# Relational attention with a residual LayerNorm: part of the mask added by accumulating DMAs, and work moved between VectorE, ScalarE and GpSimd

**Trace summary.** The page is one execution under the profiler, slowest core; times in us unless marked ns, Lnnn a source line. Parts: engine busy times, 40 slices in busy tenths (PEclk is TensorE's granted clock), DMA queues, the critical chain, the costliest instruction groups (busy, mean ns, idle before and its releaser), DMA issues.

```text
span 726.8 us, 18542 instructions
## 1 busy us (share of the span) xinstructions
PE 698.7 (96%) x5416; PEld 667.3 (92%) x5416; DVE 609.0 (84%) x1572; ACT 529.4 (73%) x1018; POOL 456.4 (63%) x514
## 2 busy tenths in 40 slices
PE   7799999999999999999999999999999999999794
PEld 7699999999999999999999999999999999999794
DVE  4787898888879988798887998798897988898674
ACT  5577787777777777777777777776877777777663
POOL 2656567594864768557583666747667385766940
PEclk9999999999999999999999999999999999999998
DMA  5976658487675866659476595756757477585612
GB/s 134 292 224 181 173 179 227 154 225 202 181 205 172 236 189 194 186 164 258 162 220 182 161 257 155 227 184 184 229 159 221 148 224 202 178 215 146 177 41 88
DMA packets 149756, 136.99 MB, mean 188 GB/s; under 512 B 84160, under 2 KB 133312, under 8 KB 149696
## 3 DMA queue, kind: packets, MB, share of 16 engines
q1 hardware_dynamic: 148384, 136.35, 64.2%
q10 hardware_dynamic: 1312, 0.01, 0.1%
HBM read 100.67 MB, written 16.78 MB: 162 GB/s over the span
## 4 chain that ended last, share of the span: by engine, by line
PE 69%; DVE 15%; issue 9%; POOL 3%; ACT 2%; DVEq 1%; DMA 0%; SPq 0%; ACTq 0%; POOLq 0%
PE ps_o L863 37%; PE ps_scores L841 21%; PE ps_sT L826 5%; DVE pT_lo L611 4%; DVE probs L606 3%; PE ps_x L851 3%; PE ps_sT L827 3%; DVE ax_lo L620 2%; DVE newton L561 1%; DVE leaky L633 1%; POOL y L423 1%; DVE y L651 1%; ACT pT_hi L457 1%; POOL x_hi L415 1%; POOL bits L409 1%
## 5 line engine op out<-in xcount | busy, mean ns | idle before, releaser
L863 PE MATMUL ps_o<-x_hi,pT_hi 128*128 128x258 f32 x1024 | 299.1, 292 | 6.9 <-POOL x_lo L417 3.9
L863 PE MATMUL ps_o<-x_hi,pT_lo 128*128 128x258 f32 x1024 | 290.5, 284 | 0.0
L863 PE MATMUL ps_o<-x_lo,pT_hi 128*128 128x258 f32 x1024 | 289.6, 283 | 0.0
L409 POOL TENSOR_SCALAR bits<-adj_rows 128x1024 bf16<-128x1024 int32 x128 | 136.7, 1068 | 187.4 <-PE ps_sT L827 152.5
L492 ACT ACTIVATE leaky<-ps_scores,steep_c 128x256 f32<-128x256 f32 (+2 forms) x192 | 111.7, 584 | 165.1 <-PE ps_scores L841 162.6
L863 PEld LDWEIGHTS ps_o<-x_hi,pT_hi 128*128 128x128 f32 x1024 | 194.4, 190 | 9.3 <-POOL x_lo L417 4.1
L863 PEld LDWEIGHTS ps_o<-x_lo,pT_hi 128*128 128x128 f32 x1024 | 195.0, 190 | 0.6
L863 PEld LDWEIGHTS ps_o<-x_hi,pT_lo 128*128 128x128 f32 x1024 | 194.1, 190 | 0.0
L611 DVE TENSOR_TENSOR pT_lo<-probs,pT_hi 128x1024 fp32r<-128x1024 f32 x128 | 181.9, 1421 | 10.4 <-ACT pT_hi L457 8.3
L457 ACT ACTIVATE pT_hi<-probs 128x1024 fp32r<-128x1024 f32 x128 | 134.6, 1051 | 14.8 <-PE ps_o L863 14.8
L841 PE MATMUL ps_scores<-xT_hi,ax_hi 128*128 128x384 f32 (+2 forms) x384 | 133.2, 347 | 4.6 <-DVE ax_lo L620 4.0
(11 more groups left out here) (78 smaller groups left out, 919.7 us busy)
## 6 DMA issues: line engine op xcount, KB each, us to landing
adj_rows<-in_adj_dram SPq DMA_DIRECT2D x128, 512.0 KB, 3.9
x_prep<-in_x_dram SPq DMA_DIRECT2D x64, 256.0 KB, 2.9
x_rows<-in_x_dram SPq DMA_DIRECT2D x64, 256.0 KB, 2.9
out_dram<-y SPq DMA_DIRECT2D x30, 512.0 KB, 3.5
maskT<-bits SPq DMA_TRANSPOSE x128, 2.9
out_dram<-y SPq DMA_DIRECT2D x1, 768.0 KB, 4.1
out_dram<-y SPq DMA_DIRECT2D x1, 256.0 KB, 4.2
a_cols<-in_L_gnn_a_rel_dram ACTq DMA_DIRECT2D x2, 2.5 KB, 3.5
```

The costliest lines, as they stand in the source:

```text
L409: pool.tensor_scalar(bits[:, j % BITS_SLOTS, :], adj_rows[:, j % ADJ_SLOTS, :], -1.0, MASKED, ALU.add, ALU.mult).then_inc(bits_ready, 1)
L863: last = pe.matmul(ps_o[:, q % 2, 0:DS], left[:, q % 2, a, :], right[:, half, a, :], start=(a == 0 and m == 0), stop=(a == TILES - 1 and m ...
```

**Starting point.**

| | before |
|---|---|
| median of three runs | 730.81 us |
| the profiled execution | 728.62 us |
| its span | 726.8 us |
| TensorE (PE) busy | 698.7 us, 96% |
| VectorE (DVE) busy | 609.0 us, 84% |
| ScalarE (ACT) busy | 529.4 us, 73% |
| GpSimd (POOL) busy | 456.4 us, 63% |
| 16 DMA engines, main queue | 64.2% of the span |
| granted TensorE clock | 0.992 of full speed |

**Task.**

```python
e_struct = jnp.einsum('bid,bjd,rd->bijr', hidden, hidden, a_rel)
...
e = jax.nn.leaky_relu(e_struct + e_time, negative_slope=0.2)
alpha = jnp.where((adj >= 1) & (adj <= 5), sel, NEG)
alpha = jax.nn.softmax(alpha, axis=-1)
x = _layernorm(x + jnp.einsum('bij,bjd->bid', alpha, x), axis=-1)
```

**Patch.** GpSimd now issues, for row tiles 2 to 7 of each graph, a DMA that adds `bits` (bf16, in SBUF) to the first c-1 blocks of the row in `leaky` (fp32, in SBUF), one step before GpSimd converts the next adjacency tile and two steps before TensorE transposes the row. TensorE waits for that DMA, transposes these blocks without a mask product, and keeps the mask product for the block next to the diagonal. The rounded `x_hi` is written by ScalarE; the rest `x_lo` stays with GpSimd. The Newton steps of all graphs but the last, and the check of every graph, are done by GpSimd in operations that it has (more of them than before: 16 a graph for the normaliser, 8 for the check, where VectorE had 12 and 6). `x_lo` is now computed last in GpSimd's step. The last graph's normaliser stays with VectorE, and has its own buffer and semaphores. VectorE waits for a check before it overwrites the maximum that the check reads.

```diff
 
-PLACES = 7
+NORM_OPS = 3 + 4 * NEWTON_STEPS
+
+
...
                           (sT_ready, (j - BITS_SLOTS) // TILES * (TILES - 1) + (j - BITS_SLOTS) % TILES, 2 * (TILES - 1)))
                 pool.tensor_scalar(bits[:, j % BITS_SLOTS, :], adj_rows[:, j % ADJ_SLOTS, :], -1.0, MASKED, ALU.add, ALU.mult).then_inc(bits_ready, 1)
 
+            def mask_row(q, loop):
+
+
+                c, half = q % TILES, q // TILES % 2
+                if c < 2:
+                    return
+                until_all(pool, loop, (bits_ready, q + 1, PAIR), (masked_ready, q - 1, PAIR))
+                pool.dma_start(blocks_of_row(half, c, 0, c - 1), bits[:, q % BITS_SLOTS, 0:(c - 1) * P].rearrange("p (a j) -> p a j", j=P),
+                               accum_op=ALU.add).then_inc(row_mask_added[q % BITS_SLOTS], 16)
+
             def split_x(g, loop):
                 half, c = g // TILES % 2, g % TILES
                 until_all(pool, loop, (x_rows_loaded[g % PAIR // 2], 16 * (g // PAIR + 1), 16),
                           (o_ready, (g // TILES - 1) * TILES, PAIR))
-                pool.tensor_scalar(x_hi[:, half, c, 0:D], x_rows[:, g % PAIR, :], 1.0, 1.0, ALU.mult, ALU.mult).then_inc(x_hi_ready, 1)
                 until(pool, x_hi_ready, g + 1, loop, PAIR)
...
 
+            def pool_rsqrt(k, result, value, tmp):
+                if k == 0:
+                    return pool.tensor_scalar(value, value, 1.0 / D ** 3, EPS, ALU.mult, ALU.add)
+                if k == 1:
+                    return pool.tensor_scalar(result.bitcast(I32), value.bitcast(I32), -0.5, RSQRT_MAGIC, ALU.mult, ALU.add)
+                if k % 4 == 2:
+                    return pool.tensor_tensor(tmp, result, result, ALU.mult)
+                if k % 4 == 3:
+                    return pool.tensor_tensor(tmp, tmp, value, ALU.mult)
+                if k % 4 == 0:
+                    return pool.tensor_scalar(tmp, tmp, -0.5, 1.5, ALU.mult, ALU.add)
+                return pool.tensor_tensor(result, result, tmp, ALU.mult)
+
+            def normaliser(n, first, last, loop):
+
+                half = n % 2
+                if first == 0:
+                    until_all(pool, loop, (squared_ready, (n + 1) * TILES, PAIR))
+                for k in range(first, last):
+                    if k > 0:
+                        until_all(pool, loop, (norm_step, n * NORM_OPS + k, 2 * NORM_OPS))
+                    pool_rsqrt(k, rstd[:, half, :], squared[:, half, :], newton[:]).then_inc(norm_step, 1)
+                if last == NORM_OPS - 1:
+                    until_all(pool, loop, (norm_step, (n + 1) * NORM_OPS - 1, 2 * NORM_OPS))
+                    pool.tensor_tensor(shift[:, half, :], row_sums[:, half * TILES:(half + 1) * TILES], rstd[:, half, :], ALU.mult).then_inc(norm_step, 1)
+                    until_all(pool, loop, (norm_step, (n + 1) * NORM_OPS, 2 * NORM_OPS))
+                    pool.tensor_scalar(shift[:, half, :], shift[:, half, :], -1.0 / D, None, ALU.mult).then_inc(norm_ready, 1)
+
+            def check_batch(n, loop):
+
+                half = n % 2
+                batch_inv, peak, sums = inv[:, half * TILES:(half + 1) * TILES], neg_max[:, half:half + 1], squared[:, half, :]
+                until_all(pool, loop, (inv_ready, (n + 1) * TILES, PAIR), (check_step, 8 * n, 16))
+                pool.tensor_scalar(bounded[:, 0:TILES], batch_inv, INV_LOW, INV_HIGH, ALU.max, ALU.min).then_inc(check_step, 1)
+                pool.tensor_scalar(bounded[:, TILES:2 * TILES], sums, SQUARES_LIMIT, None, ALU.min).then_inc(check_step, 1)
+                pool.tensor_scalar(bounded[:, 2 * TILES:], peak, -SCORE_LIMIT, SCORE_LIMIT, ALU.max, ALU.min).then_inc(check_step, 1)
+                until_all(pool, loop, (check_step, 8 * n + 3, 16))
+                pool.tensor_tensor(bounded[:, 0:TILES], bounded[:, 0:TILES], batch_inv, ALU.subtract).then_inc(check_step, 1)
+                pool.tensor_tensor(bounded[:, TILES:2 * TILES], bounded[:, TILES:2 * TILES], sums, ALU.subtract).then_inc(check_step, 1)
+                pool.tensor_tensor(bounded[:, 2 * TILES:], bounded[:, 2 * TILES:], peak, ALU.subtract).then_inc(check_step, 1)
+                until_all(pool, loop, (check_step, 8 * n + 6, 16))
+                pool.tensor_tensor(bounded[:], bounded[:], bounded[:], ALU.mult).then_inc(check_step, 1)
+                until_all(pool, loop, (check_step, 8 * n + 7, 16))
+                pool.tensor_tensor(out_of_bounds[:], out_of_bounds[:], bounded[:], ALU.add).then_inc(check_step, 1)
+
             def step(q, loop):
+                if present(q + 3, loop):
+                    mask_row(q + 3, loop)
                 if present(q + CONVERTED, loop):
                     convert(q + CONVERTED, loop)
-                if present(q + SPLIT, loop):
-                    split_x(q + SPLIT, loop)
+                if q % TILES in NORMED and q // TILES < B and present(q - TILES, loop):
+                    normaliser(q // TILES - 1, *NORMED[q % TILES], loop)
+                if q % TILES == 4 and q // TILES < B and present(q - TILES, loop):
+                    check_batch(q // TILES - 1, loop)
                 for c in APPLIED[q % TILES]:
                     g = q - q % TILES - TILES + c
                     if present(g, loop):
                         apply_norm(g, loop)
+                if present(q + SPLIT, loop):
+                    split_x(q + SPLIT, loop)
 
             steps(pool, step, -PREP, ALL)
             step(ALL, None)
@@ -440,6 +521,7 @@
             step(ALL + 1, None)
             for c in POOL_APPLIES[1]:
                 apply_norm(ALL - TILES + c, None, part=1)
+            check_batch(B - 1, None)
...
+            def raise_x(g, loop):
+                until(act, x_rows_loaded[g % PAIR // 2], 16 * (g // PAIR + 1), loop, 16)
+                until(act, o_ready, (g // TILES - 1) * TILES, loop, PAIR)
+                act.activation(x_hi[:, g // TILES % 2, g % TILES, 0:D], x_rows[:, g % PAIR, :], ACT.Copy).then_inc(x_hi_ready, 1)
 
...
+                    raise_x(q + SPLIT, loop)
                 if present(q - 3, loop):
...
-            def normaliser(q, place, loop):
-
-                k = (q % TILES - 3) * PLACES + place
-                n = q // TILES - 1
-                if not 0 <= k <= NEWTON_OPS or not present(n * TILES, loop) or n == B - 1:
-                    return
-                half = n % 2
-                sums, var = row_sums[:, half * TILES:(half + 1) * TILES], squared[:, half, :]
-                if k == 0:
-                    until(dve, squared_ready, (n + 1) * TILES, loop, PAIR)
-                else:
-                    until(dve, norm_step, n * NEWTON_OPS + k, loop, 2 * NEWTON_OPS)
-                if k < NEWTON_OPS:
-                    newton_rsqrt(k, rstd[:, half, :], var, newton[:]).then_inc(norm_step, 1)
-                else:
-                    dve.scalar_tensor_tensor(out=shift[:, half, :], in0=sums, scalar=-1.0 / D, in1=rstd[:, half, :],
-                                             op0=ALU.mult, op1=ALU.mult).then_inc(norm_ready, 1)
...
-            def check_batch(n, loop):
-
-                half = n % 2
-                batch_inv = inv[:, half * TILES:(half + 1) * TILES]
-                until(dve, inv_ready, (n + 1) * TILES, loop, PAIR)
-                dve.tensor_scalar(good[:, 0:TILES], batch_inv, INV_LOW, None, ALU.is_ge).then_inc(good_step, 1)
-                dve.tensor_scalar(good[:, TILES:TILES + 1], neg_max[:, half:half + 1], -SCORE_LIMIT, None, ALU.is_ge).then_inc(good_step, 1)
-                until(dve, good_step, 6 * n + 2, loop, 12)
-                dve.scalar_tensor_tensor(out=good[:, 0:TILES], in0=batch_inv, scalar=INV_HIGH, in1=good[:, 0:TILES],
-                                         op0=ALU.is_le, op1=ALU.mult).then_inc(good_step, 1)
-                dve.scalar_tensor_tensor(out=good[:, TILES:TILES + 1], in0=neg_max[:, half:half + 1], scalar=SCORE_LIMIT,
-                                         in1=good[:, TILES:TILES + 1], op0=ALU.is_le, op1=ALU.mult).then_inc(good_step, 1)
-                until(dve, good_step, 6 * n + 4, loop, 12)
-                until(dve, squared_ready, (n + 1) * TILES, loop, PAIR)
-                dve.scalar_tensor_tensor(out=good[:, 0:TILES], in0=squared[:, half, :], scalar=SQUARES_LIMIT, in1=good[:, 0:TILES],
-                                         op0=ALU.is_le, op1=ALU.mult).then_inc(good_step, 1)
-                until(dve, good_step, 6 * n + 5, loop, 12)
-                dve.tensor_tensor(all_good[:], all_good[:], good[:], ALU.min).then_inc(good_step, 1)
+                                         op0=ALU.mult, op1=ALU.mult).then_inc(last_norm_ready, 1)
 
             def step(q, loop):
...
                     invert(q - 2, loop)
-                normaliser(q, 0, loop)
                 if present(q - 2, loop):
                     add_x(q - 2, loop)
-                normaliser(q, 1, loop)
-                if q % TILES == 4 and present(q - 4 - TILES, loop):
```

(91 more changed lines are left out.)

1 line of the change is left out of this document (removed).

**After the run.** Run time went up by 5.6%.

The changed kernel takes 778.11 us (median of four runs, 767.94 to 785.44), against 730.6 us for the kernel before on the same chip. The ratio is 1.0559 (95% interval 1.0476 to 1.0642), so the change makes the kernel slower by about 5.6%.

What follows compares the result with a forecast made beforehand. TensorE, busy for 698.7 of 726.8 us, was taken as the bound. From 731 us, less 20 for mask products and 2 for VectorE waits, plus 1 for the last check and 3 for DMA waits, came 713 us, between 699 and 765.

Steps and rivals of the forecast that it cites:

- TensorE saves 20 us: On TensorE, 336 of 448 mask products go at 0.06 us each, 20 us, wherever TensorE does not wait.
- New waits of TensorE for 3 us: TensorE's waits for accumulating DMAs stay short, as these are issued two steps, about 11 us, ahead; 3 us allowed.
- GpSimd's load: GpSimd loses 106.9 us for x_hi, gains 368 small operations at 0.3 us, 110 us, and 96 DMA issues without known cost.
- The way to a slower kernel that was named: Added DMA pieces at 100 ns, or issues of several us, fill DMA engines or GpSimd: about 765 us; slower given 0.36.
- The count of pieces: The accumulating DMAs' 336 blocks of 128 rows make 43,008 pieces of 512 bytes on the DMA engines.
- VectorE gets lighter by 60 us: VectorE loses Newton steps and checks, an estimated 60 us, which only keeps it from becoming the bound.
- ScalarE gains 61 us and reaches 590: ScalarE gains 128 roundings at about 0.48 us, 61 us, and reaches 590 us, still below TensorE.
- Fewer waits for VectorE, 2 us: A lighter VectorE takes away a few short waits for it around each graph's start, some 2 us.
- The end costs 1 us more: The last check after the loop now runs on GpSimd and adds about 1 us.

**Why the prediction was wrong.**

The prediction said 713 us, from 20 us less on TensorE and 3 us of new waits; the kernel took 778 (5.6% more than before in the comparison). **The main cause is that GpSimd falls behind in a few steps of every graph**: the accumulating DMAs' issues (1.1 us each, 105 us in all) come on top of the Newton steps and the check that the change also gives it. With the full change, but the check left out and one Newton step instead of three, the kernel took 720.12 us, 1.1% less than before; with the DMAs out and all the rest kept it took 732.13 us, 0.5% more. So the DMAs fit with the smaller part of the new work, and the new work fits without the DMAs, but not both together. The DMAs alone, on the kernel before, don't fit either: that took 795.05 us, but with GpSimd waiting for VectorE (171.6 us) and TensorE for VectorE (50.2 us), which is another mechanism.

- **TensorE saves 20 us: right for the products, but not what the kernel kept.** 336 mask products at 0.06 us each were to go. In the run with the lighter GpSimd, whose TensorE program is that of the change, TensorE was busy for 678.5 us, against 698.7 before: 20.2 us less. In the changed kernel itself it was busy for 692.3 us. The 13.8 us between go with the clock, a term that the sum didn't have: the mean granted clock fell from 0.992 to 0.973 (0.988 in the lighter run), so for more of the time TensorE had the lower of its two levels, 1.2 GHz instead of 2.4. An estimate from these means: 5.4% of 765.9 us at the lower level against 2.4% of 717.2 us is 24 us more, which costs 12. In one graph TensorE stood 1.43 us for an accumulating DMA and 1.81 us for `x_lo`, until 402.39 us; after that its products took 0.42 us instead of 0.28 from 403.55 to 406.77 us, and the stretch from 400 to 410 us had a granted clock of 0.83. Not every such place brought it: from 440 to 450 us TensorE was busy for 7.4 us only, and the granted clock stayed at 1.00. In part, then, the waits were paid for twice, as idle time and as slower products.
- **New waits of TensorE for 3 us: this is the step that failed.** Measured were 23.8 us for the accumulating DMAs and 22.4 us for `x_lo`, of which the sum had no word (3.9 us before). The reason given, that the DMAs are issued two steps or 11 us ahead, holds only if GpSimd is in step, and it isn't: in one graph TensorE wanted the row 3.3 us after the issue (395.36 to 398.66 us) and waited 1.43 us; with the lighter GpSimd the same row of another graph was issued 8.8 us ahead of its transpose (415.59 to 424.39 us). One step with an issue, the conversion, nine Newton operations, two for the shift, the check and `x_lo` took it 11.6 us where a step lasts about 6. The work that follows is late in turn: `x_lo` for the next graph, the conversion, the operations on `y`. SyncE issues in order, so a store that waits for `y` (107.6 us in all, 18.6 before) holds up the transpose of the mask behind it, and VectorE waits (51.7 us in 17 places, 4.0 us in one before).
- **GpSimd's load was compared with the span, not with its deadlines.** The estimate of 110 us for 368 small operations measured 135 us (103.6 for the normaliser, 31.1 for the check), and the issues had no price; they measured 105.1. Yet GpSimd's share is only 76%. Without the DMAs it idled, in the graph looked at, some 3 us in each of the steps 0 to 3 and hardly at all in the steps 4 to 7, where most of the normaliser, the check and the eight `y` operations stand together. These four steps took it 22.9 us there (conversions at 360.88 and 383.82 us), as long as four steps of the kernel, and 25.4 us in the changed kernel (374.67 to 400.09 us). It can't work ahead, as its inputs come from ScalarE and VectorE in step. 96 issues that carried almost no data (1.6 MB) and for which no other engine waited still cost 19 us against the kernel without them (751.04 against 732.13), and TensorE's wait for `x_lo` went from 6.6 to 23.4 us.
- **The way to a slower kernel that was named came near the time (765 us against 778), but mostly by another mechanism, so that is luck.** It expected the DMA engines to fill with the added pieces, or an issue of several us to fill GpSimd. They did come to 86%, but they reached 89% in the run that took 720 us, and with only 96 of the 336 blocks moved, the others left without a mask, the kernel still took 763.54 us. The count of pieces was wrong as well: the queue had 29,184 packets and not 43,008, for in every second graph the blocks of a row lie side by side, and one took 84 ns (20.1% of 16 engines over 765.9 us, divided by the packets). The other half, an issue that costs GpSimd too much, is what the runs bear out, but with 1.1 us for an issue and not several, and by being late in some steps, not by filling the span.
- **VectorE gets lighter by 60 us: over-sized, and partly given back.** Without the DMAs it was busy for 565.3 us, 43.7 less than before. With them it was 599.5 us: masking took 1036 ns a tile instead of 853, and `pT_lo` 1557 instead of 1421. Both read two inputs from SBUF. The Trainium skill, "SBUF — State Buffer", section "Who interferes with whom", says that a VectorE instruction with two SBUF inputs contends with a GpSimd instruction that reads SBUF. The traces agree in that of VectorE's large groups only these two change, while the operation that adds x, with an input from PSUM, stays at 483 and 484 ns. How much they lengthen doesn't follow GpSimd's share: `pT_lo` took 1374 ns with GpSimd busy for 66% of the span (the DMAs out), and 1880 ns with 71% (the lighter GpSimd), more than anywhere. That was the fastest kernel, so this is not the main cause.
- **ScalarE gains 61 us and reaches 590: over-sized.** The roundings took 52.5 us (410 ns each), ScalarE's busy time rose by 37.9 to 567.3, and TensorE waited only 0.5 us for it. **Fewer waits for VectorE, 2 us:** TensorE's waits for `pT_lo` and `column_max` went from 5.4 to 1.3 us, so this was right in kind. **The end costs 1 us more: it was 2.6**, TensorE's wait for the result of the checks going from 5.4 to 8.0 us.

What stays open: which part of the lighter GpSimd's gain comes from the check and which from the Newton steps was not separated, and that light load was not run without the DMAs. Nor was the place of `x_lo` at the end of GpSimd's step tried alone. How the loss of the DMAs alone on the kernel before (795.05 us) splits between VectorE's longer operations and its own late inputs was not separated either.

**What to carry to other kernels.**

A helper engine at 60 or 75% of the span is not free: lay its work out step by step against what each step's results are needed for, and put new work where its slack is. A DMA issued by GpSimd cost GpSimd 0.9 to 1.1 us in its own order of work here, whether it carried 16 KB or several blocks of 64 KB, so price it like an instruction there before its bytes are priced on the DMA engines. And look at the queue of an engine that issues in order: one store that waits for a late engine delays every load and transpose behind it.

**What the runs showed of the hardware.**

An accumulating DMA's record on GpSimd took 902 ns on average for 128 pieces of 128 bytes and 1095 ns for the full rows of 128 to 768 pieces of 512 bytes, so the issue depends little on the size. The conversion behind it was recorded at 1.3 to 1.7 us instead of 1.05, overlapping the issue's end; together they took GpSimd 1.2 us more, on average, than the conversion alone. The Trainium skill, "DMA: Bandwidth & Descriptors", section "Anatomy of one DMA — SWDGE (gpsimd) path", calls the time to generate descriptors small and variable. For the latency of the DMA these runs agree, in that the landing doesn't grow with the number of pieces (median 4.6 us for 64 KB, 6.7 for 192 KB, 5.1 for 384 KB in the changed kernel). As time of GpSimd it was the cost that mattered here.

With the lighter GpSimd the DMA engines were busy for 89.0% of the span, with a mean of 222 GB/s, and TensorE waited only 1.4 us for an accumulating DMA, although the landing of the mask's transpose went from 2.9 us (median, before) to 3.6.
